# An attention and FFN kernel: the projection g, and the ScalarE and VectorE parts that read it, set ahead of the gate half of the FFN share

### What does this kernel compute?

```python
def attention(x):                         # H = 8 heads of DH = 32
    q, k, v = (lowrank(x, U, V, b) for U, V, b in ...)
    scores = einsum('bqhd,bkhd->bhqk', q, k) / DH ** 0.5
    return einsum('bhqk,bkhd->bqhd', softmax(scores), v)

def ffn(x):                               # 768 hidden units, weights int / 127
    h = silu(x @ w_gate.T) * (x @ w_up.T)
    return h @ w_down.T

x = layernorm(x + attention(x))
x = layernorm(x + ffn(x))
```

### What was edited?

In the blocks with i % 4 == 1, `make_g` goes ahead of the first half of the FFN share in TensorE's list, `high_g` goes ahead of `tanhs` in ScalarE's list, and `low_g` goes ahead of `hidden` and `output` in VectorE's list. Where c is made is as it was, and so is all else.

```diff
@@ TensorE, blocks()
                     if i % 4 == 3:
                         transpose_max(s, i)
-                    half_ffn(s, i, 0, general)
                     if i % 4 == 1:
                         make_g(s, i)
+                    half_ffn(s, i, 0, general)
                     key_scores(s, i, 1)
                     scores(s, i, 1)
@@ ScalarE, blocks()
                     if i % 4 == 3:
                         high_neg(s, i)
-                    tanhs(s, i)
                     if i % 4 == 1:
                         high_g(s, i)
+                    tanhs(s, i)
                     exps(s, i, 1)
@@ VectorE, blocks()
                     if i % 4 == 0:
                         scale_rows(s, i - 1)
+                    if i % 4 == 1:
+                        low_g(s, i)
                     hidden(s, i)
                     output(s, i)
-                    if i % 4 == 1:
-                        low_g(s, i)
                     maxima(s, i, 1)
                     gate(s, i)
```

### Where does the old version spend its time?

How to read it: one execution, slowest core, us unless ns; L and a number is a source line. 1 busy time by engine, 2 the same in 40 slices (tenths; PEclk the granted TensorE clock), 3 DMA queues, 4 the chain that set the end, 5 groups by cost and what they waited for, 6 DMA issues and landing times.

```text
span 1797.5 us, 32753 instructions
## 1 busy us (share of the span) xinstructions
PE 1680.3 (93%) x9512; PEld 1089.5 (61%) x9512; DVE 1258.9 (70%) x2422; ACT 1122.2 (62%) x2122; POOL 1397.4 (78%) x903
## 2 busy tenths in 40 slices
PE   5777999999999999999999989999999999999986
PEld 4334666666666666666666656666666666666655
DVE  4655777777777777777777757777777777777643
ACT  0345667666666766666676656666666666666643
POOL 0247988888888888888988868988888888888882
PEclk9889999999999999999999999999999999999998
DMA  4554455445545544554455444455445545544200
GB/s 107 95 103 99 87 111 113 86 94 114 108 99 105 119 86 96 111 107 101 98 119 93 97 93 106 97 114 108 90 95 111 111 98 106 119 86 95 65 24 24
DMA packets 117123, 174.93 MB, mean 97 GB/s; under 512 B 18240, under 2 KB 54720, under 8 KB 116928
## 3 DMA queue, kind: packets, MB, share of 16 engines
q1 hardware_dynamic: 116928, 172.62, 46.7%
HBM read 53.02 MB, written 16.78 MB: 39 GB/s over the span
## 4 chain that ended last, share of the span: by engine, by line
PE 84%; DVE 5%; ACT 4%; issue 3%; POOL 3%; DMA 1%; SPq 0%; ACTq 0%; POOLq 0%; DVEq 0%
PE ps_f L698 18%; PE ps_pv L638 14%; PE ps_st L623 13%; PE ps_s L602 12%; PE ps_f L712 10%; PE ps_m L649 3%; PE ps_m L669 3%; DVE gt_lo L997 3%; ACT gt_hi L797 2%; PE ps_m L680 2%; PE ps_m L569 2%; PE ps_m L659 1%; PE ps_m L589 1%; ACT tanh_g L858 1%; POOL hid_lo L449 1%
## 5 line engine op out<-in xcount | busy, mean ns | idle before, releaser
L1005 DVE TENSOR_REDUCE row_neg<-ps_s 128x1 f32<-128x512 f32 x1024 | 694.4, 683 | 305.2 <-PE ps_s L602 297.9
L824 ACT ACTIVATE probs<-ps_st 128x512 f32<-128x512 f32 x1024 | 601.6, 600 | 305.4 <-PE ps_st L623 304.6
L419 POOL TENSOR_TENSOR tile_sum<-tile_sum,probs 128x1024 f32<-128x1024 f32 x256 | 608.2, 2392 | 4.0 <-ACT probs L824 4.0
L623 PE MATMUL ps_st<-g_stack,k_stack 100*128 100x512 f32 x1024 | 452.1, 442 | 4.7 <-issue 4.4
L602 PE MATMUL ps_s<-k_stack,g_stack 98*128 98x512 f32 x1024 | 415.5, 406 | 29.6 <-issue 14.1
L698 PE MATMUL ps_f<-x_t,gu_hi 128*128 128x512 f32 x1536 | 424.9, 399 | 5.7 <-DVE tanh_g L1052 3.1
L415 POOL TENSOR_TENSOR tile_sum<-probs 128x1024 f32<-128x1024 f32 x128 | 304.1, 2397 | 104.8 <-ACT probs L824 72.7
L698 PEld LDWEIGHTS ps_f<-x_t,gu_hi 128*128 128x128 f32 x1536 | 288.3, 190 | 82.5 <-DVE tanh_g L1052 6.3
L623 PEld LDWEIGHTS ps_st<-g_stack,k_stack 100*128 100x128 f32 x1024 | 195.3, 191 | 194.9 <-issue 138.0
L638 PE MATMUL ps_pv<-probs,x_v 128*32 128x512 f32 x2048 | 276.4, 612 | 0.0
L449 POOL TENSOR_TENSOR hid_lo<-hid,hid_hi 128x512 fp32r<-128x512 f32 x192 | 247.0, 1287 | 16.9 <-ACT hid_hi L865 15.1
(11 more groups left out here) (113 smaller groups left out, 1623.6 us busy)
## 6 DMA issues: line engine op xcount, KB each, us to landing
k_stack<-xt SPq DMA_DIRECT2D x256, 128.0 KB, 2.5
g_stack<-gt_hi SPq DMA_DIRECT2D x128, 256.0 KB
x_a<-in_L_attn_x SPq DMA_DIRECT2D x32, 512.0 KB, 7.7
k_stack<-xt SPq DMA_DIRECT2D x256, 64.0 KB, 2.1
g_stack<-gt_lo SPq DMA_DIRECT2D x64, 256.0 KB
x_v<-in_L_attn_x SPq DMA_DIRECT2D x64, 256.0 KB, 6.1
x_r<-in_L_attn_x SPq DMA_DIRECT2D x32, 512.0 KB, 6.7
out_x<-x SPq DMA_DIRECT2D x32, 512.0 KB, 2.7
```

The source lines that it names most:

```text
L419: nc.gpsimd.tensor_tensor(total, total, probs[:, here % RING, heads, :], ALU.add).then_inc(add_done, 1)
L623: mm(ps_st[:, j % 2, :], k_stack[0:ROWS, slot, k * P:(k + 1) * P], g_stack[0:ROWS, slot, :], start=True, stop=True).then_inc(st_ready, 1)
L824: nc.scalar.activation(probs[:, here % RING, j, :], ps_st[:, j % 2, :], ACT.Exp).then_inc(exp_done, 1)
L1005: v.tensor_reduce(row_neg[:, g, j, q:q + 1], ps_s[:, q % 2, :], AX.X, ALU.max, negate=True).then_inc(max_done, 1)
```

### How fast was the old version?

| | before |
|---|---|
| median of 3 runs | 1800.73 us |
| time of the profiled execution | 1799.3 us |
| its span | 1797.5 us |
| mean granted clock of TensorE | 0.983 |
| TensorE matmuls busy | 1680.3 us (93%) |
| VectorE busy | 1258.9 us (70%) |
| ScalarE busy | 1122.2 us (62%) |
| GpSimd busy | 1397.4 us (78%) |
| share of the chain that ended last | TensorE 84%, VectorE 5%, ScalarE 4% |
| from the start of g to the start of the next product on TensorE | 0.68 us |
| `gt_hi` on ScalarE, `gt_lo` on VectorE, one each | 0.69 us, 0.75 us |
| number of g, of `gt_hi`, of `gt_lo`, of c | 64 each |

### Did it help?

Change in run time: -0.98%.

| | before | after |
|---|---|---|
| median | 1800.56 us (4 runs) | 1784.29 us (4 runs, 1780.30 to 1785.70) |
| ratio to before | | 0.9902, 95% interval 0.9883 to 0.9921 |
| time of the profiled execution, its span | 1799.3, 1797.5 us | 1785.7, 1783.9 us |
| mean granted clock of TensorE | 0.983 | 0.981 |
| TensorE busy | 1680.3 us | 1681.3 us |

The kernel became 1.0% faster, 16.3 us by the medians. The last two rows are medians of 28 distances each, from the start of one group of probability sums on TensorE to the start of the next (line 649), between about 200 and 1670 us of each trace. The two together are one step of the pipeline.

What follows compares the result with a forecast made beforehand. The prediction took TensorE, busy for 93% of the span, to bound the kernel. It summed 1800.7 - 16 (blocks i = 1) + 3 (blocks i = 5) = 1787 us, with a range of 1768 to 1797.

Steps and rivals of the forecast that it cites:

- The wait of 39.5 us at c should be gone in both kinds of block: TensorE before c, blocks i = 1 and i = 5: 64 idle times of 0.62 us for gt_lo, 39.5 us in all, should go.
- The sums of the probabilities need the bank next and wait for ScalarE's copy of c: TensorE's sums after c: they wait for ScalarE's copy of c, so not all of the 39.5 us stays gained.
- Block i = 1: 0.5 us gained each, 16 us in all: Sums in block i = 1: start near 904.9 instead of 905.37, a gain of 0.5 us, 32 times, 16 us.
- the sum of ScalarE's durations: ScalarE in block i = 1: 0.60 for tanh, 1.07 for two exponentials, 0.68 for the copy; c is out at 904.8.
- The start of tanh: ScalarE in block i = 1: tanh would start at 902.43 instead of 901.75, as the gate product comes 0.68 us later.
- Block i = 5: a loss of 0.1 us each, 3 us in all, from the hidden tile that now stands behind gt_lo: Block i = 5: hidden ends on VectorE at about 928.3, the copy of c comes some 0.1 us later, about 3 us lost.
- ScalarE's work up to the copy of c: ScalarE: what it does from tanh up to the copy of c was taken to keep its length.
- The strongest way to a slower time: Block i = 5: late hidden tile delays the copy of c and sums by 0.7 us, costing 22 us against 16 gained: 1807 us.

### Why was the prediction right, and which terms were off?

The kernel took 1784.3 us where 1787 had been forecast, in a range of 1768 to 1797. The main cause of the gain: in the blocks i = 1, TensorE no longer waits for gt_lo before it makes c, and the sums of the probabilities that follow come 0.6 to 0.7 us earlier, 32 times. With the change made in block i = 1 alone the kernel took 1784.1 us; with it made in block i = 5 alone, 1801.1 us against 1800.3 us before.

- **The wait of 39.5 us at c should be gone in both kinds of block.** Right: 3.8 us of it are left on the matmuls, all in the first 151 us. The reported 0.62 us for each understates what was gained. From the first instruction of the gate half to c it took 3.34 us before (900.54 to 903.88), and from the first of g to c 2.56 us after (894.72 to 897.28), with the same work between: 0.78 us. The profile reports 0.40 us for a product whose successor starts 0.23 us later, and idle time is counted only from that reported end. The Trainium skill says on this, in "Perfetto Trace Analysis", "Summary: the profiler window per engine type", that TensorE's reported end is an estimate. No row here can show where a product really ends; the trace fits in that the reported times of two products overlap, with 0.40 us reported and 0.23 us between starts.
- **The sums of the probabilities need the bank next and wait for ScalarE's copy of c.** Right, and the reason why only half of the 39.5 us came out. After the change 29 waits of about 0.6 us stand before the sums, all in blocks i = 5, 18.4 us in all. With the copy of c put ahead of the hidden tile and the third exponential on ScalarE, the half-step that ends with these sums fell from 24.75 to 23.96 us.
- **Block i = 1: 0.5 us gained each, 16 us in all.** The direction was right, the size too small: the steady half-step fell from 27.19 to 26.57 us, which over 32 steps is 20 us. The step that failed is the sum of ScalarE's durations, 0.60 for tanh, 1.07 for two exponentials and 0.68 for the copy. The start of tanh was forecast right, 1.89 us after TensorE's first instruction of this stretch (gate half before, g after) against 1.90 measured. But the exponential after it starts 0.50 us later, not 0.60, so the copy of c started 3.35 us into the stretch and not 3.56, and that is the missing gain: 0.47 by the forecast's own rows, 0.67 us in the block read here (sums 4.83 us into the stretch before, 4.16 after). The Trainium skill says in "ScalarE: Activation LUTs", "What ACT_TABLE_LOAD costs", that activations back to back overlap by about 93 ns. The trace agrees: tanh at 896.62, reported as 0.60 us, and the next start at 897.12, an overlap of 0.10 us.
- **Block i = 5: a loss of 0.1 us each, 3 us in all, from the hidden tile that now stands behind gt_lo.** Measured: 24.74 to 24.75 us, neither gain nor loss. The mechanism is real and larger than forecast: with the change on TensorE and ScalarE but VectorE's list put back, the half-step was 24.50 us and the kernel took 1776.4 us, so the late hidden tile costs 0.25 us. It cancelled a gain of 0.24 us that the forecast put at nothing, since it took ScalarE's work up to the copy of c as unchanged. Before, the copy was itself held back by c, though the profile marks no idle time there: it began 0.62 us after the exponential ahead of it (928.66 to 929.28), against 0.49 us with VectorE's list put back (916.83 to 917.32). And the exponentials now follow tanh, after 0.50 us, where they followed gt_hi, after 0.58 us.
- **Not in the forecast: about 3.5 us given back.** The two half-steps alone, by their medians, would give 20 us, and 16.3 came out. In 5 of 28 steady steps the first row scores of a group came 0.1 to 0.95 us later than in the others, 2.1 us in all (before: in none). In three of them the profile marks a wait for the transfer of c, and in all five the copies ahead of it in the sync engine's queue took longer to issue. In the worst one:
```profile
971.71 2.06 SPq L333 DMA_DIRECT2D k_stack<-xt  x1
973.81 0.60 SPq L332 DMA_DIRECT2D k_stack<-xt  x1
...
983.92 0.49 PE L602 MATMUL ps_s<-k_stack,g_stack 98*128 98x512 f32 x1 [0.78 <-DMA g_stack<-c_rows]
```
With four of the eight copies of x-transposed for each group left out, no step had such a delay, and the kernel with the full change took 1781.0 us instead of 1784.3 (the intervals overlap). In the steady steps c was issued 0.72 us after the start of the sums before and after the change alike. Why the slow issues came more often after it (c more than 1 us after the sums in 7 of 28 steps, before in 2) stays open.

Both misses of size made the forecast gain too small, by about 4 and 3 us, and the time given back took about 3.5 us off again. That the sum came within 3 us of the result is therefore in part luck; the mechanism, a full gain in one kind of block and none in the other, is what was foreseen. The strongest way to a slower time, 0.7 us lost in each block i = 5, did not occur: the loss was 0.01 us.

### What carries over to other kernels?

When a wait on a shared buffer is taken away, follow the buffer to its next user: the gain is what is left after that user's own wait, and here it was 0.62 us in one kind of block and nothing in the other. Compute such chains from start to start, not by reported durations, on ScalarE and on TensorE alike. And when one engine's operation is moved ahead of another, look whether the engine has idle time before the moved one: an operation that fits into that gap should stay in front.

### What did the runs show of the hardware that was not expected?

- On ScalarE an operation of 0.60 us by the profile holds the engine for 0.50 us when the next is ready. On TensorE a product of 0.40 us is followed after 0.23 us, so that a real wait of 0.78 us showed as 0.62.
- The sync engine's queue issues one copy every 0.64 us, eight in a row before the ones of g. In the kernel with the copy of c first, the transfer of c was issued at 920.47:
```profile
917.23 0.59 SPq L332 DMA_DIRECT2D k_stack<-xt  x1
917.87 0.60 SPq L333 DMA_DIRECT2D k_stack<-xt  x1
918.51 1.26 SPq L339 DMA_DIRECT2D g_stack<-gt_hi  x2
919.82 0.61 SPq L339 DMA_DIRECT2D g_stack<-gt_lo  x1
920.47 0.71 SPq L343 DMA_DIRECT2D g_stack<-c_rows  x1
```
The first scores of the group started at 927.33, 6.9 us later; in the kernel after, 7.4 us lay between (924.36 and 931.74). The queue issued c at its own pace, so the sums that came 0.8 us earlier shortened the lead of this transfer.
- Two more limits stood within the 0.79 us that the early copy of c set free in a step. Behind the copy of c TensorE met the transfer of c, and with that out of the way GpSimd's last low part of the hidden tile (0.47 us), though GpSimd is busy for only 78% of the span.
